# One ring of seven PSUM banks, halved exponential and expert steps, paired maxima in layer 1 and a new order of steps in a two-layer cross-attention kernel

## The diff under test

The three ring banks and the two pairs become one ring of seven banks. A `unit` of layer 0 and of layer 1's self-attention, and an `fc1` of layer 0, take two banks of the ring, one after the other, each with its own signals; ScalarE works on each half as it comes. The other `unit` and `fc1` steps take one bank. Nothing is borrowed any more. In layer 1's self-attention a `max` step handles two heads in one bank, with one product for the mask and one reduction over both. The maxima's row becomes the first of a head's 32, and in layer 1 `mt` copies only that row, two heads on VectorE and two on ScalarE, in place of an addition over the head's 32 rows. The warm-up has 18 products in place of 32. The list is written anew throughout; its first part is shown.

```diff
-HR = 3 * HD
+PARTS = 1
-BANKS = 3
+BANKS = 7
-WARM_UP = 32
+WARM_UP = 18
...
 def n_max(a):
-    return {0: 2 * HT * GH, 1: 2 * HT, 2: 2 * HALVES * GH, 3: 2}[a]
+    return {0: 2 * HT * GH, 1: 2 * HT, 2: HALVES * GH, 3: 2}[a]
...
 ORDER = """
-    norma sa; normb sa; normc sa; norma ctx; normb ctx; turn sa; normc ctx; turn ctx; qproj 0 1 0; qproj 0 0 1;
-    qproj 0 0 0; kproj 0 0 0; kproj 0 1 0; kproj 0 0 1; ckproj 0; kproj 0 1 1; qproj 0 1 1; vproj 0; max 0 0 0 *4;
-    turn ctx1; max 0 0 0 *4; max 0 0 1; mt 0 0 0; max 0 0 0; maskr; max 0 0 1; unit 0 0 0; max 0 0 0; unit 0 0 0;
...
+    norma sa; normb sa; normc sa; norma ctx; turn sa; normb ctx; kproj 0 0 0; kproj 0 0 1; qproj 0 1 1; qproj 0 0 1;
+    qproj 0 1 0; qproj 0 0 0; normc ctx; kproj 0 1 0; kproj 0 1 1; max 0 0 0 *3; turn ctx; max 0 0 0 *6; ckproj 0;
+    mt 0 0 0; vproj 0; max 0 0 0; max 0 0 1; maskr; max 0 0 0; unit 0 0 0; max 0 0 0; unit 0 0 0; max 0 0 0;
...
-EARLY = [("kproj", 0, 0, 0), ("kproj", 0, 0, 1), ("qproj", 0, 0, 0), ("kproj", 0, 1, 0)]
-RING = {s: i for i, s in enumerate(s for s in PLAN if s[0] in RING_KINDS and s not in EARLY)}
+def n_banks(s):
+
+    return 2 if s[0] == "unit" and s[1] < 3 or s[0:2] == ("fc1", 0) else 1
+
+
+RING, _n = {}, 0
+for _s in PLAN:
+    if _s[0] in RING_KINDS:
+        RING[_s] = _n
+        _n += n_banks(_s)
...
-        ps_sc = [ctx.enter_context(nc.psum_tensor(f"ps_sc{i}", [128, 2, S], f32)) for i in range(2)]
...
+        def bank_of(s, part=0):
+            return ps[(RING[s] + part) % BANKS]
...
+                elif s[0:2] == ("mt", 2):
+
+                    gp = s[3]
+                    wait_written(act, s)
+                    for j in (2, 3):
+                        if j == 3:
+                            act.wait_ge(mrows_half, ORD2[s] + 1)
+                        ins = act.activation(q1_m[R * j:R * j + 1, 2 * gp:2 * gp + 2, j, :],
+                                             bank_of(s)[R * j:R * j + 1, 0:256].rearrange("p (g n) -> p g n", g=2),
+                                             ACT.Identity)
+                    ins.then_inc(signals(s)[1], 1)
...
-                    act.activation(P[t % PRING][0:p, :, 0:w], ps_sc[t % 2][0:p, :, 0:w], ACT.Exp,
-                                   scale=float(HD) ** -0.5, **hidden_keys).then_inc(wide_done, 1)
+                    for part in range(n_banks(s)):
+                        wait_written(act, s, part)
+                        dst, src = P[t % PRING][0:p, part, :], bank_of(s, part)[0:p, :]
+                        if a == 3:
+                            dst, src = P[t % PRING][0:p, :, 0:256], src.rearrange("p (j n) -> p j n", j=2)
+                        act.activation(dst, src, ACT.Exp, scale=float(HD) ** -0.5,
+                                       **hidden_keys).then_inc(signals(s, part)[1], 1)
...
+            def wait_free(s, part):
+
+                i = RING[s] + part
+                if i >= BANKS:
+                    pe.wait_ge(done[i % BANKS], i // BANKS)
...
-                            pe.matmul(bank[:, 0:256], ident_r[:, :], mask_r[:, ks], start=True, stop=False)
-                            pe.matmul(bank[:, 0:256], q1_m[:, 2 * gp + g, j, :], k1[:, 2 * gp + g, ks],
-                                      start=False, stop=True).then_inc(bank_written, 1)
+                            pe.matmul(bank[:, :], ident_r[:, :], mask_r[:, ks].unsqueeze(1).to_broadcast([128, 2, 256]),
+                                      start=True, stop=False)
+                            for jj in range(2):
+                                ins = pe.matmul(bank[:, jj * 256:(jj + 1) * 256], q1_m[:, 2 * gp + g, 2 * j2 + jj, :],
+                                                k1[:, 2 * gp + g, ks], start=False, stop=jj == 1)
+                            ins.then_inc(bank_written, 1)
...
-                        dve.tensor_reduce(m_half[i % 2][:, kh, g, j:j + 1], bank[:, 0:256], AX.X, ALU.max,
+                        dve.tensor_reduce(m_half[i % 2][:, kh, g, 2 * j2:2 * j2 + 2],
+                                          bank[:, :].rearrange("p (j k) -> p j k", j=2), AX.X, ALU.max,
                                           negate=True).then_inc(bank_done, 1)
...
-                    for r in [slice(0, 128)] if a != 2 else [slice(R * j, R * (j + 1)) for j in range(GH)]:
-                        dst = q[a][:, gs, queries(a, h)] if a != 2 else q1_m[r, gs, r.start // R, :]
-                        ins = dve.tensor_tensor(dst, maxima[r, :, :], dst.bitcast(f32), ALU.add)
-                    ins.then_inc(bank_done, 1)
+                    if a == 2:
+
+                        for j in (0, 1):
+                            ins = dve.tensor_copy(q1_m[R * j:R * j + 1, gs, j, :], maxima[R * j:R * j + 1, :, :])
+                        ins.then_inc(mrows_half, 1)
+                    else:
+                        dst = q[a][:, gs, queries(a, h)]
+                        dve.tensor_tensor(dst, maxima, dst.bitcast(f32), ALU.add).then_inc(bank_done, 1)
```

More of the change, by code:

```diff
@@ new lines @@
+    mt 0 0 0; vproj 0; max 0 0 0; max 0 0 1; maskr; max 0 0 0; unit 0 0 0; max 0 0 0; unit 0 0 0; max 0 0 0;
+    unit 0 0 0; max 0 0 0; turn ctx1; max 0 0 0 *2; max 0 0 1; av 0 0 0; unit 0 0 0; max 0 0 1 *2; mt 0 0 0;
+    resid 0 0; max 0 0 1 *2; av 0 0 0; unit 0 0 0; max 0 1 0; max 0 0 1; unit 0 0 0; max 0 0 1; unit 0 0 0;
+    max 0 1 0; unit 0 0 0; max 0 0 1; mt 0 0 1; max 0 1 0; max 0 0 1 *3; av 0 0 0 *2; max 0 0 1; unit 0 0 1;
+    oev 0 0 0; max 0 1 0; resid 0 1; max 0 0 1 *2; unit 0 0 1 *2; max 0 0 1; max 0 1 0; unit 0 0 1; mt 0 0 1;
@@ new lines @@
+    max 0 1 0 *2; unit 0 0 1; max 0 1 1 *2; max 0 1 0 *2; unit 0 0 1; max 0 1 1; max 0 1 0; otr 0 0 0; av 0 0 1 *2;
+    max 0 1 1; unit 0 0 1; mt 0 1 0; max 0 1 1 *2; unit 0 0 1; max 0 1 0; av 0 0 1; max 0 1 1; max 0 1 0 *2;
+    av 0 0 1; oev 0 0 1; max 0 1 1; unit 0 1 0; otr 0 0 1; max 0 1 0; unit 0 1 0; wsplit; max 0 1 0; wsplit;
+    mt 0 1 1; max 0 1 0; aturn 0 0; unit 0 1 0; av 0 1 0; max 0 1 1; wsplit *2; unit 0 1 0; mt 0 1 0; max 0 1 1;
+    oproj 0 0; max 0 1 1; norma caq 0; unit 0 1 0 *2; av 0 1 0; unit 0 1 1 *2; av 0 1 0; normb caq 0; normc caq 0;
@@ new lines @@
+    unit 0 1 0; max 0 1 1 *2; turn caq 0; max 0 1 1 *3; unit 0 1 0; qproj 1 0 0; qproj 1 0 1; unit 0 1 1; av 0 1 0;
+    oev 0 1 0; unit 0 1 1; mt 0 1 1; max 1 0 0; resid 1 0; max 1 0 1; max 1 0 0; av 0 1 1; unit 0 1 1; max 1 0 0;
+    unit 0 1 1 *3; otr 0 1 0; av 0 1 1 *2; max 1 0 1 *2; av 0 1 1; max 1 0 1; oev 0 1 1; max 1 0 0; otr 0 1 1;
+    cvproj 0; mt 1 0 1; aturn 0 1; mt 1 0 0; oproj 0 1; unit 1 0 0; qzero; unit 1 0 0; norma caq 1; normb caq 1;
+    unit 1 0 1; normc caq 1; unit 1 0 1; av 1 0 0; oev 1 0 0; turn caq 1; otr 1 0 0; wsplit; qproj 1 1 0;
@@ new lines @@
+    qproj 1 1 1; av 1 0 1; oev 1 0 1; max 1 1 0; otr 1 0 1; max 1 1 1; max 1 1 0 *2; watt 2; aturn 1 0; max 1 1 0;
+    max 1 1 1; oproj 1 0; mt 1 1 0; max 1 1 1 *2; unit 1 1 0; wsplit; resid 1 1; norma moe 0; mt 1 1 1; unit 1 1 0;
+    unit 1 1 1 *2; normb moe 0; av 1 1 0; oev 1 1 0; normc moe 0; turn moe 0; av 1 1 1; route 0 0; otr 1 1 0;
+    oev 1 1 1; otr 1 1 1; fc1 0 0 *2; aturn 1 1; wsplit; fc1 0 0; oproj 1 1; fc1 0 0; watt 3; fc1 0 0; rgate 0 0;
+    fc2 0 0; norma moe 1; fc1 0 0 *2; normb moe 1; fc2 0 0; wsplit; gturn 0 0; normc moe 1; fc2 0 0; turn moe 1;
@@ new lines @@
+    fc2 0 0; fc1 0 0; route 0 1; rgate 0 1; fc1 0 1 *2; gbias 0 0; fc2 0 0 *3; gturn 0 1; fc1 0 1; gbias 0 1;
+    fc2 0 1; fc2 0 0; fc2 0 1; fc1 0 1; fc2 0 1 *2; fc1 0 1; turn x1 0; fc1 0 1; fc2 0 1; kproj 2 0 0; qproj 2 0 0;
+    wload; qproj 2 0 1; ckproj 1; fc2 0 1; fc1 0 1 *2; kproj 2 1 0; fc2 0 1 *2; max 2 0 1; max 2 0 0 *2; turn x1 1;
+    max 2 0 0 *2; kproj 2 0 1; kproj 2 1 1; max 2 0 0 *3; wload; max 2 0 0; mcols 2 0 0; max 2 0 1 *2; mt 2 0 0;
+    max 2 0 1 *2; wload; max 2 0 1 *2; unit 2 0 0; max 2 0 1; mcols 2 0 1; unit 2 0 0; vproj 2; wload; unit 2 0 0;
@@ new lines @@
+    mt 2 0 1; unit 2 0 0; av 2 0 0; unit 2 0 1 *3; av 2 0 0; wload; oev 2 0 0; unit 2 0 1; av 2 0 1 *2; otr 2 0 0;
+    resid 2 0; oev 2 0 1; wload; otr 2 0 1; cvproj 1; aturn 2 0; oproj 2 0; norma ln1; normb ln1; normc ln1;
+    turn ln1; resid 3 0; qproj 3 0 1; qproj 3 0 0; max 3 0 1 *2; wload; max 3 0 0 *2; wload; mt 3 0 1; mt 3 0 0;
+    unit 3 0 1 *2; unit 3 0 0 *2; av 3 0 1; oev 3 0 1; av 3 0 0; otr 3 0 1; oev 3 0 0; otr 3 0 0; aturn 3 0;
+    oproj 3 0; norma ln2; normb ln2; normc ln2; turn ln2; route 1 0; rsoft 1 0; rgate 1 0; fc1 1 0 *3; resid 4 0;
@@ L132 @@
+    fc1 1 0; gturn 1 0; fc2 1 0; fc1 1 0 *3; fc2 1 0 *3; fc1 1 0; gbias 1 0; fc2 1 0 *4; norma ln3; normb ln3; final
 """
@@ L167 @@
 ACCUMULATED = [s for s in PLAN if s[0] in ("fc2", "gbias")]
+ORD2 = {s: i for i, s in enumerate(s for s in PLAN if s[0:2] == ("mt", 2))}
 MLO = {s: i for i, s in enumerate(s for s in PLAN if s[0:2] == ("turn", "moe"))}
@@ L256, in build @@
         zeros_ready, k_moved = sem("zeros_ready"), [sem("k_moved0"), sem("k_moved1")]
```

(130 more changed lines are left out.)

59 lines of the change are left out of this document (10 added, 49 removed).

## What the kernel has to compute

```python
# layer 0
q = _ln(latents, sa_ln_g, sa_ln_b)
x = latents + _mha(q, q, sa_in_w, sa_in_b, sa_out_w, sa_out_b)
qc = _ln(x, ca_q_ln_g, ca_q_ln_b)
kv = _ln(tokens, ca_kv_ln_g, ca_kv_ln_b)
x = x + _mha(qc, kv, ca_in_w, ca_in_b, ca_out_w, ca_out_b)
return _fuse_moe(x, ...)     # top 2 of 8 experts, gelu between fc1 and fc2
# in _mha and in layer 1's _attn
scores = jnp.einsum('bhqd,bhkd->bhqk', q, k) / jnp.sqrt(jnp.float32(dh))
attn = jax.nn.softmax(scores, axis=-1)
out = jnp.einsum('bhqk,bhkd->bhqd', attn, v)
# layer 1: causal self-attention, cross-attention, experts, each with a layer norm after the sum
```

## Baseline

| | before |
|---|---|
| median of 3 runs | 250.48 us |
| profiled execution | 251.6 us, slowest core's span 249.4 us |
| spans of the 8 cores | 246.3 to 249.4 us |
| mean granted TensorE clock of the cores | 0.917 to 0.931 |
| TensorE (PE) busy | 217.5 us, 87% |
| VectorE (DVE) busy | 151.4 us, 61% |
| ScalarE (ACT) busy | 137.1 us, 55% |
| GpSimd (POOL) busy | 39.7 us, 16% |

### Profiler output for the unedited kernel

One profiled execution on the slowest core, in us unless ns is written; L12 is line 12 of the kernel. 1 busy time (PEld: TensorE's weight loads), 2 busy tenths in 40 slices (PEclk: granted clock), 3 DMA queues, 4 the chain that ended last, 5 costly groups with the idle time before them and its releaser, 6 DMA issues.

```text
span 249.4 us, 4677 instructions; the slowest of 8 cores (246.3 to 249.4 us)
## 1 busy us (share of the span) xinstructions
PE 217.5 (87%) x1715; PEld 177.4 (71%) x1715; DVE 151.4 (61%) x467; ACT 137.1 (55%) x249; POOL 39.7 (16%) x68
## 2 busy tenths in 40 slices
PE   7995899999997987888899999999978964857992
PEld 7984486766675755457899999889867743627992
DVE  7758779998898486696362432673679423433033
ACT  8586033746566937467937549434053843315870
POOL 8004485000063001006000100000000242001000
PEclk9999559999999999999999999999999997555899
DMA  6913765000014003000030206423200000000000
GB/s 157 285 65 86 183 210 196 5 1 3 0 33 138 1 3 105 0 3 1 3 106 4 84 3 205 131 87 80 88 4 0 3 0 0 3 0 1 0 0 11
DMA packets 7389, 14.25 MB, mean 57 GB/s; under 512 B 883, under 2 KB 1736, under 8 KB 7368
## 3 DMA queue, kind: packets, MB, share of 16 engines
q1 hardware_dynamic: 7368, 13.97, 18.8%
HBM read 12.86 MB, written 0.07 MB: 52 GB/s over the span
## 4 chain that ended last, share of the span: by engine, by line
PE 55%; DVE 19%; issue 15%; ACT 7%; DMA 1%; POOL 1%; SPq 1%; POOLq 0%; DVEq 0%; ACTq 0%
PE ps_ring L845 10%; PE ps_o L753 8%; PE ps_sc L723 7%; PE ps_ring L657 7%; PE ps_o L577 4%; DVE m_cols L977 4%; DVE k_m L931 3%; PE ps_ring L616 3%; PE ps_ring L571 2%; ACT hi_part L497 2%; ACT P L540 2%; PE ps_sc L830 2%; PE ps_sc L832 2%; PE ps_sc L831 2%; DVE m_cols L986 1%
## 5 line engine op out<-in xcount | busy, mean ns | idle before, releaser
L540 ACT ACTIVATE P<-ps_sc 128x1024 f32<-128x1024 f32 (+2 forms) x46 | 43.8, 987 | 37.3 <-PE ps_sc L723 29.8
L977 DVE TENSOR_REDUCE m_cols<-ps_ring 128x1 fp32r<-128x512 f32 x64 | 40.6, 683 | 6.5 <-PE ps_ring L657 6.3
L550 ACT ACTIVATE P<-ps_sc,cols 128x256 f32<-128x256 f32 (+1 forms) x96 | 33.5, 455 | 17.1 <-PE ps_sc L832 15.7
L845 PE MATMUL ps_ring<-w,P 128*128 128x128 f32 x320 | 38.5, 276 | 0.0
L845 PEld LDWEIGHTS ps_ring<-w,P 128*128 128x128 f32 x320 | 37.0, 192 | 0.4
L657 PE MATMUL ps_ring<-k_m,q 128*128 128x512 f32 x64 | 27.9, 505 | 2.7 <-DMA k_m<-k_st 2.4
L1107 DVE SCALAR_TENSOR_TENSOR x<-ps_ring,comb,x 128x128 f32<-128x128 f32 x39 | 12.2, 346 | 18.9 <-PE ps_ring L845 18.5
L497 ACT ACTIVATE hi_part<-ps_ring,cols 128x256 fp32r<-128x256 f32 (+2 forms) x40 | 17.5, 540 | 9.7 <-PE ps_ring L616 6.6
L723 PE MATMUL ps_sc<-q,k_m 128*128 128x256 f32 x128 | 21.6, 299 | 0.0
L723 PEld LDWEIGHTS ps_sc<-q,k_m 128*128 128x128 f32 x128 | 19.9, 203 | 2.3 <-DVE q L1003 0.5
L753 PE MATMUL ps_o<-P,v_aug 128*32 128x256 f32 (+1 forms) x384 | 21.2, 348 | 0.4 <-ACT P L540 0.4
(11 more groups left out here) (150 smaller groups left out, 371.1 us busy)
## 6 DMA issues: line engine op xcount, KB each, us to landing
w<-in_w SPq DMA_DIRECT2D x24, 256.0 KB, 3.7
watt<-in_watt SPq DMA_DIRECT2D x4, 512.0 KB, 5.4
w_raw<-in_w SPq DMA_DIRECT2D x8, 256.0 KB, 3.4
k_m<-k_st SPq DMA_DIRECT2D x8, 128.0 KB, 2.6
rows<-in_rows SPq DMA_DIRECT2D x1, 896.0 KB, 9.0
watt<-in_watt SPq DMA_DIRECT2D x4, 128.0 KB, 5.1
w_raw<-in_mask SPq DMA_DIRECT2D x2, 256.0 KB, 8.8
x<-in_x SPq DMA_DIRECT2D x1, 256.0 KB, 3.2
```

What stands on the lines that cost most here:

```text
L540: act.activation(P[t % PRING][0:p, :, 0:w], ps_sc[t % 2][0:p, :, 0:w], ACT.Exp, scale=float(HD) ** -0.5, **hidden_keys).then_inc(wide_done, 1)
L550: ins = act.activation(dst, src, ACT.Gelu, bias=col(COL_B1 + (L * E + e) * NC + c))
L845: ins = pe.matmul(bank[:, i * 128:(i + 1) * 128], hidden(P[t % PRING], L, c)[:, i * 128:(i + 1) * 128], w, start=c == 0, stop=c == NC - 1)
L977: dve.tensor_reduce(heads[:, t, g, j:j + 1], bank[:, :], AX.X, ALU.max, negate=True).then_inc(bank_done, 1)
```

## Forecast, written ahead of the run

The kernel waits for its head, then VectorE and TensorE are nearly full to the first attention's end. Terms -2.3 -2.5 -2.5 -2 +0.5 = -8.8 us gave 241.7 us; predicted 241.5 us, 8 in 10 between 235 and 247.5.

## Measured

The edit saved 2.8% of the run time.

| | before | after |
|---|---|---|
| median of 4 runs | 250.37 us | 243.62 us |
| ratio to before | 1 | 0.9715 (95% interval 0.967 to 0.976) |
| profiled execution | 251.6 us | 243.14 us |
| slowest core's span | 249.4 us | 241.1 us |
| TensorE busy (slowest core) | 217.5 us | 207.4 us |

A forecast was written before the change was run, and what follows sets the result against it.

The forecast's parts named there:

- the 4.8 us for the start: Before the first maxima: 2.3 us from the shorter warm-up and 2.5 us more from key projections ahead of queries.
- The warm-up worth 2.3 us by itself: Head of the program: 18 warm-up products instead of 32 end sooner, so everything behind starts about 2.3 us sooner.
- Keys first, worth 2.5 us more: Head: key copies go at about 15 us instead of 20.84, first maximum near 20 to 21; 2.5 us more.
- A shorter stretch of low clock worth 2.5 us: Between 25 and 31 us, granted clock 0.50 after TensorE's idle time: a shorter gap saves part, 2.5 us.
- Two microseconds for run-ahead and paired maxima: Rest of the list: seven banks let TensorE run ahead through joints, layer 1's maxima become 16 wide reductions; together 2 us.
- Exponentials in halves: ScalarE: 0.16 us more for each of some 40, 6.5 us in all, mostly off the path; 0.5 us lost.
- The other side: In-order ring: banks held by exponentials block maxima, 0.3 us at each of 46 steps, 14 us, about 255 us; slower 0.07.

## Afterwards

### Why the prediction was right in the time and wrong in the reason

The prediction was 241.5 us, between 235 and 247.5, and the kernel took 243.62. It took the gain for a sum of parts (an earlier start, a shorter stretch of low clock, run-ahead, and halves as a loss), each worth its price by itself. That is what failed, and that the sum came near is in part luck: the 4.8 us for the start, over half of it, came to nothing measurable without the ring.

**The main cause.** Two changes together make most of the gain, and with the old list behind them neither has one alone. The start was put forward: keys before queries, the context's turn and projections behind the first maxima, and a shorter warm-up. The first maximum then runs at 19.5 us instead of 25.1 (medians of the cores). And in the ring any step may take any of the seven banks, where maxima and projections had only three of the same seven. TensorE can so work further ahead of the engines that empty the banks, and VectorE, busy 47.4 of the 50 us from 20 to 70, is kept fed from the earlier start. With two banks less, at the full clock in both, the cores take 54.5 us from first to last maximum instead of 49.

| banks | start of the list | rest of the list | ratio to before (95% interval) |
|---|---|---|---|
| 3 and 2 pairs | new | old | 0.9994 (0.9963 to 1.0026) |
| 3 and 2 pairs | new | new | 1.053 (1.0494 to 1.0567) |
| ring of 7 | old | old | 0.9976 (0.9942 to 1.001) |
| ring of 7 | new | old | 0.9814 (0.9783 to 0.9846) |
| ring of 7 | old | new | 0.9897 (0.9839 to 0.9956) |
| ring of 7 | new | new | 0.9715 (0.967 to 0.976) |
| ring of 5 | new | new | 1.0077 (1.0049 to 1.0106) |

The ring in this table comes with halved exponentials, paired maxima and row copies, which were never run apart from it. The new start is worth 0.06% on the old banks, which is nothing that can be told from zero, and 0.9814 / 0.9976 = 1.6% less time in the ring; the rest of the list brings another 1.0% there (0.9715 / 0.9814).

**The warm-up worth 2.3 us by itself: wrong.** The forecast was that with 18 products everything behind starts 2.3 us sooner. The rows were read rightly, and the tokens were turned at 9.2 us. But the step behind it in the old list was the context's turn, whose input was ready only at 11.8 us, so the projections came 1.3 us sooner and not 2.3. With the shorter warm-up alone the kernel took 0.4% more time (1.0005 to 1.0075): the slowest core of its profile had half clock from 11.2 to 18 us, and its first maximum at 27.3 us. The saving needed the other order. What TensorE waits for next should have been looked up for every step behind the one that moved.

**Keys first, worth 2.5 us more: right at the first maximum, wrong to the end.** Key projections ahead of the query projections were to send the key copies off sooner. The first maximum came 5.6 us sooner (4.8 forecast for both steps of the start together). On the old banks the same start made the first maximum 5.7 us earlier and the last only 1.8 (77.0 to 75.2). The stage from first to last maximum grew from 51.9 to 55.8 us. In part that is work moved into it, the context's turn and projections. But the ring took the same work in: with the old list the stage was 50.4 us there, and with the new start 51.1. The prediction assumed that a stage moves as a block when its start moves.

**A shorter stretch of low clock worth 2.5 us: the size came out, how much of it is clock stays open.** A shorter gap in TensorE's work was to keep the granted clock from 0.50 for part of the time. From first to last maximum the changed kernel takes 49.5 us instead of 51.9, so 2.4 us less. But with the new list on seven banks and the old start, six cores had the clock down for about 10.4 us between 13 and 50 us and two for 3.7 (worked out as twice the stretch times one minus its mean clock). The six took 48.3 us on average for the stage, the two 47.7: some 0.6 us for 6.7 us of half clock. Other kernels paid more for such a difference. With five banks the cores with 6.7 us of half clock took 55.5 us for the stage and those with none 54.5. On the old banks with the new start the core with 13.3 us of it took 56.7 and the one with 6.7 took 54.7. Most cores of the kernel before have some 10.4 us of half clock here and those of the changed one 3.7 or none, so an estimate from these differences is 0.6 to 2 us for the clock, out of the 2.4. It isn't the only thing that sets the stage: in the changed kernel with five banks, four cores kept the full clock and still had their last maximum at 73.8 to 74.0 us, where the two cores with seven banks and the full clock have it at 68.3 and 68.5.

**Two microseconds for run-ahead and paired maxima, one term among four: the term was misread.** Run-ahead is no term of its own (with the ring and the old list the kernel took 0.9976 of the time before, 0.9942 to 1.001) but the condition for the others. Cut from seven banks to five, the changed kernel went from 0.9715 to 1.0077, and VectorE was busy 44.1 instead of 47.4 of the 50 us from 20 to 70 at equal clock. The paired maxima took 9.9 us of VectorE's time where the single ones took 11.9, yet the stretch from layer 0's last fc1 to layer 1's first grew from 54.3 to 55.0 us. What they are worth alone was not measured.

**Exponentials in halves, 6.5 us more on ScalarE and 0.5 us of the time: the first oversized, the second not measured.** The price was taken from the duration of one instruction, 0.16 us more for a unit. Each exponential of 1,024 columns became two of 512. Halves that follow each other overlap in the trace: 68 keep ScalarE busy 35.6 us, where 34 wholes took 33.8, which is 0.05 us more for a unit. With the masked and the 77-row units (6.4 to 7.5 and 10.0 to 10.3 us) the exponentials cost 3.2 us more of ScalarE's time and not 6.5. ScalarE's whole busy time rose by 1.0 us. No run had the ring with whole exponentials, so the halves' own worth stays open.

**The other side, one ring blocking maxima behind exponentials for 255 us: did not come with seven banks.** With the ring and the old list the kernel took 251.34 us against 252.01. With five banks the time did come, 254.55 us, but exponentials were the smaller part of the wait: in the first attention TensorE then waited 3.7 us for reductions and 1.3 for exponentials before maxima, against 1.5 and 0.4 with seven.

### What to carry to other kernels

An earlier start is worth only what the stage behind it can take in: find the buffer that couples the two engines there (here the free PSUM banks) before pricing the start, and test the start and the buffers together, as each alone may show nothing. A list of steps is fitted to its buffers: the list that gained 2.85% on one ring of seven banks lost 5.3% on the same seven banks split into three and two pairs. When idle work like a warm-up is cut, look at the step behind the next one, and at the clock in the gap that it leaves, on every core.

### What the runs showed of the hardware

- The gap that the short warm-up leaves can cost the clock. In the kernel with that change alone core 4's warm-up ended at 7.14 us, TensorE was busy 1.14 of the 3 us from 6 to 9 and 0.85 of the next 3, and then had 0.50 granted (1.2 GHz) from 12 to 14 us; its eight query products took 3.70 us. Core 0's warm-up ended at 8.71 us (busy 2.70 and 0.86 of the same stretches), and it kept 1.00 and took 1.94. The Trainium skill ("TensorE: Matmul & The Clock Gate", section "Why this matters for your kernels") advises against idle gaps between bursts of products for this reason; the trace of core 4 agrees, and on core 0, with a shorter gap, the clock stayed.
- Where the same 18 products end differs from core to core, and the clock goes with it. In the six profiled kernels with 18 products they ended between 7.1 and 8.8 us. All seven cores where they ended at 7.35 us or sooner had half clock from 11.2 to 11.6 us on, and of the other 41 cores one did, from 13.1 us. With 32 products none of 24 cores did before 20 us. In the changed kernel two cores fell in this way, and their first maxima came at 20.9 and 20.1 us instead of 19.2 to 19.5. A median hides such cores, and the slowest core pays.
- What half clock on TensorE cost from first to last maximum, where VectorE is nearly full, differs with the kernel: for 6.7 us of it about 0.6 us with seven banks and the old start, 1 us with five banks, and 2 us on the old banks with the new start.
